# Router exponentials from tanh, a table loaded earlier, and the router weights turned later

## What was changed

The router's exponentials are no longer made by ScalarE's Exp. VectorE subtracts the maximum (`below_top`), ScalarE computes t = tanh(z/2), and VectorE makes exp(z) = (1 + t) / (1 - t) and the sum. A SiLU on one element is placed ahead of ScalarE's part in the second norm. The turned weights use bank 3 in place of bank 0; TensorE turns them after chunk 7 and its projection and after the SiLU of chunk 6, and VectorE copies them out after the low part of chunk 3. The first projection no longer waits for that copy.

```diff
--- before.py
+++ after.py
@@ -46,6 +46,8 @@
     DVE_HIGH = 2
     ACT_HIGH = 4
     LAST_B2_AT = 13
+    ROUTE_TURNED_AT = 3
+    WEIGHTS_AT = 6
     WEIGH_LAG = 10
     WARM_START = 10
     WARM_KEYS = 2
@@ -80,7 +82,7 @@
 
         more_hid_ps = {4: bank[4], 5: bank[2], 6: bank[3]}
         hid_ps, y_ps = [bank[5], bank[7], bank[1], bank[6]], [bank[0], bank[2], bank[4]]
-        weightT_ps = bank[0]
+        weightT_ps = bank[3]
 
         last_y_ps, accT_ps = [bank[2], bank[3], bank[4], bank[5]], bank[0]
         warm_ps = bank[7]
@@ -148,6 +150,10 @@
 
         negtop = sb("negtop", [P, T])
 
+        below_top = sb("below_top", [P, T, E])
+        gate_tanh = sb("gate_tanh", [P, T, E])
+        gate_down = sb("gate_down", [P, T, E])
+        gate_inv = sb("gate_inv", [P, T, E])
         gate = sb("gate", [P, T, 2 * E])
         gate_rest = sb("gate_rest", [P, T, 2 * E])
         gate_sum = sb("gate_sum", [P, T])
@@ -186,8 +192,8 @@
             sem(n) for n in ("x1T_tp", "x1T_ready", "mix_ready", "x1s_ready", "rstd1_ready", "zb_ready", "x2_ready"))
         rstd2_ready, u2_act, u2_dve, u2_tp, n2T_act, n2T_dve, n2h_act, n2h_dve, n2l_ready, resid_ready = (
             sem(n) for n in ("rstd2_ready", "u2_act", "u2_dve", "u2_tp", "n2T_act", "n2T_dve", "n2h_act", "n2h_dve", "n2l_ready", "resid_ready"))
-        logit_ready, negtop_ready, gate_ready, pads_ready, weight_ready, weightT_tp, weightT_ready = (
-            sem(n) for n in ("logit_ready", "negtop_ready", "gate_ready", "pads_ready", "weight_ready", "weightT_tp", "weightT_ready"))
+        logit_ready, below_top_ready, tanh_ready, weight_ready, weightT_tp, weightT_ready = (
+            sem(n) for n in ("logit_ready", "below_top_ready", "tanh_ready", "weight_ready", "weightT_tp", "weightT_ready"))
         shift1_ready, shift2_ready = sem("shift1_ready"), sem("shift2_ready")
         weights_out, spread_in, resid_b2_ready = (
             sem("weights_out"), [sem(f"spread_in{e}") for e in range(E - 1)], sem("resid_b2_ready"))
@@ -382,6 +388,9 @@
             x1_turned(3)
             first_high(2)
 
+            act.wait_ge(warm_set, 1)
+            nc.scalar.activation(warm[:], warm[:], ACT.Silu)
+
             act.wait_ge(shift2_ready, 1)
             nc.scalar.activation(u2[:, 1], x2[:, 1], ACT.Identity, bias=shift2[:, 1:2], scale=rstd2[:, 1:2]).then_inc(u2_act, 1)
 
@@ -398,12 +407,10 @@
                 nc.scalar.activation(x1s[:, i], x1[:, i], ACT.Identity, bias=shift1[:, i:i + 1]).then_inc(x1s_ready, 1)
             second_high(3)
 
-            act.wait_ge(pads_ready, 1)
-            for i in range(T):
-                b, k = i // TB, i % TB
-                act.wait_ge(negtop_ready, b + 1)
-                nc.scalar.activation(gate[:, i, 0:E], logit_ps[b][:, k * E:(k + 1) * E], ACT.Exp, bias=negtop[:, i:i + 1],
-                                     accum_out=gate_sum[:, i:i + 1]).then_inc(gate_ready, 1)
+
+            for b in range(B):
+                act.wait_ge(below_top_ready, b + 1)
+                nc.scalar.activation(gate_tanh[:, pair(b)], below_top[:, pair(b)], ACT.Tanh, scale=0.5).then_inc(tanh_ready, 1)
 
             def silu(n):
                 act.wait_ge(hid_mm, n + 1)
@@ -491,7 +498,7 @@
 
             nc.vector.memset(zeros[:], 0.0).then_inc(zeros_ready, 1)
             nc.vector.memset(warm[:], 0.0).then_inc(warm_set, 1)
-            nc.vector.memset(gate[:], -1.0).then_inc(pads_ready, 1)
+            step(nc.vector.memset(gate[:], -1.0))
             step(nc.vector.memset(wanted[:], -1.0))
             step(nc.vector.memset(meanvar[:], 1.0))
 
@@ -656,7 +663,11 @@
             def route_top(b):
                 logits = logit_ps[b][:, 0:TB * E].rearrange("p (t e) -> p t e", e=E)
                 dve.wait_ge(logit_ready, b + 1)
-                nc.vector.reduce_max(negtop[:, pair(b)], logits, AX_X, negate=True).then_inc(negtop_ready, 1)
+                step(nc.vector.reduce_max(negtop[:, pair(b)], logits, AX_X, negate=True))
+                settle()
+                nc.vector.tensor_tensor(below_top[:, pair(b)], logits,
+                                        negtop[:, pair(b)].unsqueeze(2).broadcast_to([P, TB, E]),
+                                        ALU.add).then_inc(below_top_ready, 1)
 
 
             row_max(0)
@@ -736,10 +747,20 @@
             route_top(1)
             n2_low(1)
 
+            def route_exps():
+                dve.wait_ge(tanh_ready, B)
+                step(nc.vector.tensor_scalar(gate_down[:], gate_tanh[:], -1.0, 1.0, ALU.mult, ALU.add))
+                settle()
+                step(nc.vector.reciprocal(gate_inv[:], gate_down[:]))
+                settle()
+                step(nc.vector.scalar_tensor_tensor(out=gate[:, :, 0:E], in0=gate_tanh[:], scalar=1.0, in1=gate_inv[:],
+                                                    op0=ALU.add, op1=ALU.mult))
+                settle()
+
             def route_largest():
-                dve.wait_ge(gate_ready, T)
                 for i in range(T):
                     step(nc.vector.max(top8[:, i], gate[:, i, 0:E]))
+                step(nc.vector.tensor_reduce(gate_sum[:], gate[:, :, 0:E], AX_X, ALU.add))
                 settle()
                 step(nc.vector.reciprocal(gate_rec[:], gate_sum[:]))
                 step(nc.vector.tensor_copy(wanted[:, :, 0:TOP_K], top8[:, :, 0:TOP_K]))
@@ -797,13 +818,15 @@
                 nc.vector.scalar_tensor_tensor(out=resid[:, i], in0=b2_last[:], scalar=weight[:, i, E - 1:E],
                                                in1=resid[:, i], op0=ALU.mult, op1=ALU.add).then_inc(resid_b2_ready, 1)
 
+            route_exps()
             route_largest()
             route_pick()
             route_weights()
-            route_turned()
             weighing = {e * FC + WEIGH_LAG: e for e in range(E - 1)}
             for n in range(LAST):
                 low_part(n)
+                if n == ROUTE_TURNED_AT:
+                    route_turned()
                 if n % FC == 3 and n // FC + ACT_HIGH < E:
                     first_high(n // FC + ACT_HIGH)
                     if n // FC + ACT_HIGH < E - 1:
@@ -989,7 +1012,7 @@
                 e, w = n // FC, slice((n % FC) * P, (n % FC + 1) * P)
                 if n in more_hid_ps:
 
-                    pe.wait_ge(gate_ready, T)
+                    pe.wait_ge(below_top_ready, B)
                 else:
                     pe.wait_ge(hid_ready, n - H_BANKS + 1)
                 if n % FC == 0:
@@ -1003,9 +1026,6 @@
                     pe.wait_ge(w2l_ready, e + 1)
                     if e >= Y_BANKS:
                         pe.wait_ge(y_part_ready, e - Y_BANKS + 1)
-                if n == 0:
-
-                    pe.wait_ge(weightT_ready, 1)
                 if n < DVE_HIGH:
                     pe.wait_ge(first_hidh_ready, n + 1)
                 else:
@@ -1028,6 +1048,7 @@
 
             def turn_weights():
                 pe.wait_ge(weight_ready, 1)
+                pe.wait_ge(hid_ready, WEIGHTS_AT + 1)
                 nc.tensor.transpose(weightT_ps[0:T * E, 0:P], weight[:].rearrange("p t e -> p (t e)"),
                                     ident[:]).then_inc(weightT_tp, 1)
 
@@ -1044,10 +1065,10 @@
                 early_hidden(n, 1)
             for n in range(H_BANKS, NCH):
                 hidden(n)
-                if n == H_BANKS:
-                    turn_weights()
                 if n >= LAG:
                     project(n - LAG)
+                if n == WEIGHTS_AT + 1:
+                    turn_weights()
             for n in range(NCH - LAG, LAST):
                 project(n)
             project_last(LAST)
```

## What the kernel has to compute

```python
x = x + xattn(layernorm(x), ctx, ctx)
n = layer_norm(x, g1, be1)
x = x + n + (n @ mix_w + mix_b)
res = x
flat = layer_norm(x, g2, be2).reshape(-1, D)
probs = jax.nn.softmax(flat @ router_w, axis=-1)
topw, topi = jax.lax.top_k(probs, TOP_K)
combine = jnp.sum(jax.nn.one_hot(topi, E) * topw[..., None], axis=1)
h = jax.nn.silu(jnp.einsum('td,edf->tef', flat, w1) + b1)
y = jnp.einsum('tef,efd->ted', h, w2) + b2
out = res + jnp.einsum('te,ted->td', combine, y)
```

## Baseline

| | before |
|---|---|
| median of 3 runs | 81.3 us (81.06 to 81.88) |
| the profiled execution | 80.94 us, of it a span of 79.2 us in the trace |
| granted TensorE clock, mean | 0.978 |
| TensorE (PE) busy | 71.5 us (90%) |
| VectorE (DVE) busy | 68.0 us (86%) |
| ScalarE (ACT) busy | 52.8 us (67%) |
| GpSimd (POOL) busy | 35.3 us (45%) |
| chain that ended last | PE 82%, DVE 13% |

### One profiled run, no edit

The page is one execution under the profiler, slowest core; times in us unless marked ns, Lnnn a source line. Parts: engine busy times, 40 slices in busy tenths (PEclk is TensorE's granted clock), DMA queues, the critical chain, the costliest instruction groups (busy, mean ns, idle before and its releaser), DMA issues.

```text
span 79.2 us, 1262 instructions
## 1 busy us (share of the span) xinstructions
PE 71.5 (90%) x349; PEld 54.2 (68%) x350; DVE 68.0 (86%) x203; ACT 52.8 (67%) x114; POOL 35.3 (45%) x35
## 2 busy tenths in 40 slices
PE   4999999998924999968999999999999999999960
PEld 1333647996602799717888888888888888889950
DVE  2899889589999967699999999999999999973570
ACT  6107879656304999938997969989669979980000
POOL 5007256620000499980590870029935918077000
PEclk9999999999999858999999999999999999999999
DMA  0686879999900000005984000000000000000004
GB/s 2 161 248 171 186 216 343 351 330 333 282 24 0 0 4 0 0 8 143 326 297 162 0 4 8 0 0 0 0 0 0 0 0 0 0 0 8 0 6 126
DMA packets 9234, 7.40 MB, mean 93 GB/s; under 512 B 696, under 2 KB 7308, under 8 KB 9228
## 3 DMA queue, kind: packets, MB, share of 16 engines
q1 hardware_dynamic: 9228, 7.32, 30.6%
HBM read 7.04 MB, written 0.28 MB: 93 GB/s over the span
## 4 chain that ended last, share of the span: by engine, by line
PE 82%; DVE 13%; issue 1%; DVEq 0%
PE bank L968 18%; PE bank L972 18%; PE bank L969 17%; PE bank L833 8%; PE bank L837 7%; PE bank L1024 5%; PE bank L875 4%; PE bank L898 3%; DVE hidl L773 2%; PE bank L961 2%; DVE hidh L767 1%; DVE stats L632 1%; DVE x L569 1%; DVE x L627 1%; DVE zb L618 1%
## 5 line engine op out<-in xcount | busy, mean ns | idle before, releaser
L773 DVE TENSOR_TENSOR hidl<-probs,hidh 128x512 fp32r<-128x512 f32 x28 | 27.7, 1031 | 0.1
L413 ACT ACTIVATE probs<-bank,const_cols 128x512 f32<-128x512 f32 x32 | 21.7, 690 | 5.3 <-DVE hidl L773 5.1
L265 POOL TENSOR_TENSOR w1l<-w1s,w1h 128x512 fp32r<-128x512 f32 x8 | 11.3, 1416 | 18.1 <-DVE qn L636 9.9
L420 ACT CAST hidh<-probs 128x512 fp32r<-128x512 f32 x26 | 16.1, 617 | 0.7 <-PE bank L972 0.7
L968 PE MATMUL bank<-n2h,w1h 128*128 128x512 f32 (+1 forms) x36 | 14.2, 394 | 0.0
L303 POOL TENSOR_TENSOR pT<-pT 128x512 f32<-128x512 f32 x5 | 8.6, 1718 | 12.5 <-DVE pT L784 12.4
L969 PE MATMUL bank<-n2h,w1l 128*128 128x512 f32 (+1 forms) x36 | 13.8, 384 | 0.0
L972 PE MATMUL bank<-n2l,w1h 128*128 128x512 f32 (+1 forms) x36 | 13.8, 382 | 0.0
L972 PE MATMUL bank<-hidl,w2h 128*128 128x512 f32 x28 | 11.0, 393 | 0.9 <-DVE hidl L773 0.9
L968 PE MATMUL bank<-hidh,w2h 128*128 128x512 f32 x28 | 11.1, 397 | 0.1
L969 PE MATMUL bank<-hidh,w2l 128*128 128x512 f32 x28 | 11.0, 393 | 0.0
(11 more groups left out here) (121 smaller groups left out, 111.7 us busy)
## 6 DMA issues: line engine op xcount, KB each, us to landing
w1s<-in_L_ffn_w_dram SPq DMA_DIRECT2D x8, 256.0 KB, 6.1
w2s<-in_L_ffn_w_dram SPq DMA_DIRECT2D x8, 256.0 KB, 6.1
weight_all<-weight_rows SPq DMA_DIRECT2D x7, 256.0 KB, 4.9
kv<-in_ctx_dram SPq DMA_DIRECT2D x2, 256.0 KB, 3.4
xs<-in_x_dram SPq DMA_DIRECT2D x2, 128.0 KB, 2.2
out_dram<-result SPq DMA_DIRECT2D x2, 128.0 KB, 1.8
mixw<-in_L_ffn_mix_w_dram SPq DMA_DIRECT2D x1, 64.0 KB, 1.8
mixb<-in_L_ffn_mix_b_dram SPq DMA_DIRECT2D x1, 64.0 KB, 3.4
```

Of the source, the lines that this page charges most:

```text
L265: nc.gpsimd.tensor_tensor(w1l[:, e], w1s[:, e], w1h[:, e].bitcast(F32), ALU.subtract).then_inc(w1l_ready, 1)
L413: nc.scalar.activation(hid[:, n % H_BUFS], chunk_ps(n)[:], ACT.Silu, bias=const_cols[:, n:n + 1]).then_inc(hid_ready, 1)
L420: nc.scalar.copy(hidh[:, n % H_BUFS], hid[:, n % H_BUFS]).then_inc(hidh_ready, 1)
L773: nc.vector.tensor_tensor(hidl[:, n % H_BUFS], hid[:, n % H_BUFS], hidh[:, n % H_BUFS].bitcast(F32), ALU.subtract).then_inc(hidl_ready, 1)
```

## On the chip

The kernel now needs 2.5% more time.

| | before | changed |
|---|---|---|
| median of the timed runs | 81.21 us (81.06 to 81.88, 4 runs) | 84.62 us (83.15 to 86.98, 4 runs) |
| ratio | 1 | 1.0248 (95% interval 1.014 to 1.0355) |
| profiled execution, its span | 80.94 us, 79.2 us | 83.56 us, 81.8 us |
| both kernels again, in a later measurement | 81.40 us | 83.06 us, ratio 1.0198 (1.011 to 1.0285) |

Two of the changed kernel's four runs (85.68 and 86.98 us) were disturbed, and the ratio leaves them out and rests on 83.15 and 83.56 us. The kernel is slower, by 2.1 us here and by 1.7 us in the later measurement.

A forecast was written before the change was run, and what follows sets the result against it. Behind the routing TensorE was taken to set the pace, except where the first chunk's low part comes late. The terms -0.1 + 1.15 + 0.1 gave about +1.1 us, so 82.4 us, range 81.1 to 83.0.

The forecast's parts named there:

- The wait in front of the turn: TensorE, before turning the weights behind the eighth chunk's products, stands about 1.15 us until the seventh SiLU frees the bank.
- The routing on VectorE: Before the first chunk's cast: added small operations near 0.2 us each, cast near 32.7 instead of 33.01.
- 0.36 us wait: VectorE's wait for the exponentials in the routing, which some of the added operations were to replace.
- The first low part: First chunk's cast and subtraction on VectorE: the 0.3 us earlier cast is lost in the overlap with GpSimd's differences.
- GpSimd's pair: GpSimd's two differences, from 32.59 to 35.30, beside VectorE's first-chunk work; while they stay put, 0.3 us is lost.
- -0.1: First term of the forecast sum, a gain of 0.1 us, not assigned to a step by name.
- The table load: ScalarE's 1.28 us load in front of the first SiLUs goes, but is off the path that sets the time.
- Sum: Whole kernel: -0.1 + 1.15 + 0.1, about +1.1 us; slower by over 1% given chance 0.58.
- The way to no loss: First chunk's cast starts before GpSimd's first difference at 32.59; low part ends about 1 us sooner, time 81.4 us.

## Afterwards

### Why the prediction was right on the turn and wrong on the time

The main cause of the slower time is the turn of the router weights placed in bank 3, which is free only behind the seventh SiLU. With the exponentials made as before and only the turn changed, the kernel took 82.63 us against 81.26 us before (ratio 1.0184, interval 1.0107 to 1.026); with the same late turn in bank 4, behind the fifth SiLU, it took 81.29 us (1.0007, 0.9966 to 1.0049). In the changed kernel itself bank 4 brought the time to 81.91 us (1.0074) from 83.06 us in its repeat (1.0198).

- **The wait in front of the turn.** Forecast at 1.15 us, with 0.1 for the turn, all of it kept to the end. Right in kind. With the old exponentials TensorE began the ninth chunk at 39.08 instead of 37.62 us: 1.46 us, 0.21 more than forecast. The SiLU's end was foreseen (38.8, measured 38.81); 0.14 us between it and the turn was left out, and from 37.62 to 38.8 it is nearly 1.2 us, not 1.15. In the changed kernel the dent was 1.78 us in both of its traces. There the fifth SiLU also started 0.39 us behind the low part that it waits for (36.63 to 37.02), where it took 0.09 us before.
- **The routing on VectorE, the step that failed.** The prediction counted one subtraction, three small operations and a sum at 0.2 us each, partly in place of a 0.36 us wait, and put the first chunk's cast at 32.7. It started at 35.48. What failed is the price of the operations. The three for the exponentials filled 1.32 us, where 0.6 was counted, and the copy of the wanted values took 1.03, since they lay beside GpSimd's; with GpSimd held back they filled 0.83 and took 0.14, and the cast started at 32.63 us, near the forecast. The prediction had used this overlap for the cast and the subtraction alone, and not for the operations that it moved. How much of the delay is the tanh's depends on how GpSimd's operations lie. The norm's low part took 1.51 us after 0.58, but also 1.34 and 1.38 in the two kernels with the exponentials as before and only the turn changed. Counted from the first turn of the second norm's values, the cast started at 10.5 us in all three traces with tanh and GpSimd left alone, at 9.1 us in these two, and at 8.3 in the one trace of the kernel before.
- **The first low part.** It was forecast to end unchanged at 35.85, GpSimd's pair being in the way. It ended at 36.63: 0.78 us later, of which 0.20 us came from ahead of the change. The reason held with the old exponentials, though the cast was 0.7 us later there and not earlier (35.83); but with the tanh the cast came so late that it met no GpSimd at all. By time, the tanh part without the long wait cost 1.0074 over 1.0007, about 0.5 us, with intervals that overlap (1.0029 to 1.0118, 0.9966 to 1.0049); the sum had -0.1, against its own text, by which the gain is lost.
- **The table load.** Forecast as off the path, and it was. The first SiLU started at 31.70 us instead of 31.43, held by TensorE, which itself waited for the norm's low part; nothing of the 1.28 us came back.
- **Sum.** Forecast +1.1 us and 82.4, outside whose range of 81.1 to 83.0 the median of 84.62 and all four runs lie; the repeat's median is 83.06. In the trace the terms are 0.58 and 1.78 us against -0.1 and 1.25, and 0.20 us from before the change. From the first turn of the second norm's values to the ninth chunk both traces of the changed kernel took 15.2 us and the one of the kernel before 12.87. The medians differ by less than these 2.35 us, by 1.7 to 2.1; the one trace of before is from an execution 0.3 us quicker than its median.
- **The way to no loss** that the prediction named, a cast ahead of GpSimd's first difference, did not come about: in the experiments that left GpSimd alone the cast started at 33.27 at the earliest.

What stays open: removing the wait brought back 1.73 us at the ninth chunk (from the first turn of the second norm's values to the ninth chunk 15.22 us, with bank 4 13.49), but only 1.15 us in the median, and 1.0 us by the ratios, which were taken on two chips. With the exponentials by Exp and bank 4 the ninth chunk came 0.29 us later than before by the same measure, and the time was the same. In the two kernels with bank 4, TensorE then went on at 1.400 us per chunk, against 1.387 in the kernel before, the changed one and the one with the old exponentials and bank 3; that is 0.3 us over the 23 steps that follow. No run tells why, nor why the fifth SiLU started late. There is one trace of the kernel before, so how often its norm's low part is as short as 0.58 us isn't known.

### What to carry to other kernels

Before a step is moved in the program of an engine that goes through it in order, look up when the buffer it writes comes free: here the late place cost nothing that could be measured, while the wait for the bank's last reader cost more than a microsecond. On VectorE, a chain of small operations is priced by what GpSimd runs beside it too, and not by their own durations alone, and a small shift can bring others into that overlap. A table load taken out of one place is worth what waits for it there, here nothing.

### What the runs showed of the hardware

- An operation of 8 columns took 1.03 us beside GpSimd and 0.14 us without; a reciprocal of 32 columns took 0.35 us in both.
- GpSimd is slowed as well: its four residual sums took 1.74 us together in the kernel before, and 2.99 us in the kernel before with GpSimd held back, where VectorE's low parts ran beside them.
- TensorE's granted clock stayed at its upper level (2.4 GHz, 1.00 in the profile) from 27 to 33 us in the kernel before with GpSimd held, and was at its lower one (1.2 GHz, 0.50) from 27 to beyond 30 in the kernel before, though the two are alike until about 29.5 us, and both had the same wait of 2.42 us ahead. The first low part followed VectorE's chain in both.
- The pace of 1.400 instead of 1.387 us per chunk, told above.
